# A Mamba, attention and expert kernel: a gate product and two step products in other slots, the input statistics on ScalarE, and other shares of the first attention maxima

## What was changed

The second gate product (g = 1) goes from unit 12 to unit 6, in bank ROW as before. Step product 2 is written to SIDE instead of ROW, and product 3 goes to unit 12 behind it. The mean and variance of the input rows of chunks 2 to 7 are taken by ScalarE, with accumulating Copy and Square passes in units 6 and 7, instead of by VectorE in unit 8; the rows are loaded one unit earlier. In attention head 1 has 7 early maxima and head 2 has 13, in place of 16; nine jobs are added beside others in heads 0 and 1. Head 0's first maxima are written to their final place without a copy. GpSimd fills the ones of the keys (32 x 12288 bf16) before it waits for the values, not after.

```diff
-GATE_UNITS = 12, 12, 8, 3
+GATE_UNITS = 12, 6, 8, 3
 GATE_BANKS = SIDE, ROW, ROW, ROW
-GATE_ORDER = 3, 2, 0, 1
+GATE_ORDER = 3, 1, 2, 0
...
# SyncE, by unit
+                if s == 4:
+                    load_x(c + 2)
...
-                if s == 5:
-                    load_x(c + 2)
...
# GpSimd
-                nc.gpsimd.tensor_tensor(shift[:, X0, :], mv[:, X0, :, 0], minus, ALU.mult)...
+                nc.gpsimd.tensor_tensor(shift[:, X0, :], mv[:, X0, :, 0], minus if c < 2 else powers[:, 3, :], ALU.mult)...
...
# VectorE, by unit
-                if s == 8 and c + 2 < NCH:
-                    input_statistics(c + 2)
...
-                if s == 8 and c + 2 < NCH:
-                    variances()
...
# ScalarE
+            def input_means(c):
+                act.wait_ge(x_in, 16 * c)
+                act.wait_ge(shift_ready[X0], c)
+                act.wait_ge(xT_ps, KT * c)
+                for t in range(TT):
+                    nc.scalar.activation(xm[:, t, :], tokens_in(c)[:, t, :], ACT.Copy, scale=-float(D) ** -1.5,
+                                         accum_out=mv[:, X0, t, 0:1]).then_inc(means_ready, 1)
+
+            def input_variances(c):
+                act.wait_ge(means_ready, TT * (c - 1))
+                for t in range(TT):
+                    last = nc.scalar.activation(xm[:, t, :], tokens_in(c)[:, t, :], ACT.Square, scale=float(D) ** -0.5,
+                                                bias=mv[:, X0, t, 0:1], accum_out=mv[:, X0, t, 1:2])
+                last.then_inc(var_ready[X0], 1)
...
+                if s == 6 and c + 2 < NCH:
+                    input_means(c + 2)
+                if s == 7 and c + 2 < NCH:
+                    input_variances(c + 2)
...
                 if s == 11 and front:
-                    step_value(c + 1, 2, ROW)
+                    step_value(c + 1, 2, SIDE)
...
# TensorE, step_input
-                if c and j == 3:
-                    pe.wait_ge(abs_done, CT * c + 2)
-                    pe.wait_ge(relu_done, CT * c + 2)
+                if c and j >= 2:
+                    pe.wait_ge(abs_done, CT * c + j)
+                    pe.wait_ge(relu_done, CT * c + j)
...
# TensorE, state_row
-                if state in (12, 13) and front:
-                    pe.wait_ge(abs_done, CT * (c + 1) + 1 + 2 * (state - 12))
-                    pe.wait_ge(relu_done, CT * (c + 1) + 1 + 2 * (state - 12))
+                if state == 12 and front:
+                    pe.wait_ge(abs_done, CT * (c + 1) + 1)
+                    pe.wait_ge(relu_done, CT * (c + 1) + 1)
...
# TensorE, by unit
                 if s == 11 and front:
-                    step_input(c + 1, 2, ROW)
+                    step_input(c + 1, 2, SIDE)
+                if s == 12 and front:
                     step_input(c + 1, 3, SIDE)
...
# attention
-FIRST_ROWS_JOB = 7
+FEWER_EARLY = {1: 7, 2: 13}
+FEWER_AHEAD = {0: 7, 1: 7}
+DOUBLED = {0: 6, 1: 3}
+def early_jobs(b):
+    return FEWER_EARLY.get(b, EARLY)
+def ahead_of_rows(b):
+    return FEWER_AHEAD.get(b, ROWS_JOB)
...
# GpSimd
-            pool.wait_ge(v_in, 16)
-            value_copy(0)
-            pool.wait_ge(vh_ready, 1)
             nc.gpsimd.memset(kst[KR:P, :], 1.0).then_inc(ones_set, 1)
...
             pool.wait_ge(consts, 3 + P // VW)
-            for h in range(1, H):
+            pool.wait_ge(v_in, 16)
+            for h in range(H):
...
# VectorE
-                    dst = mx_early if n < EARLY else mx
+                    dst = mx_early if b and n < EARLY else mx
...
-                dve.wait_ge(max_done, b * MAX_JOBS + EARLY)
-                nc.vector.tensor_copy(mx[:, 0:EARLY], mx_early[:, :])
+                if b:
+                    take_maxima(b, early_jobs(b), EARLY)
+                    dve.wait_ge(max_done, b * MAX_JOBS + EARLY)
+                    nc.vector.tensor_copy(mx[:, 0:EARLY], mx_early[:, :])
...
# TensorE, one_head and ahead of it
-                jobs = [(h, n) for h, n0, n1 in ((b + 1, EARLY, MAX_JOBS), (b + 2, 0, EARLY)) if h < NB
+                jobs = [(h, n) for h, n0, n1 in ((b + 1, early_jobs(b + 1), MAX_JOBS), (b + 2, 0, early_jobs(b + 2))) if h < NB
...
                             max_job(*jobs.pop(0))
+                        if n % 4 == 0 and v < DOUBLED.get(b, 0):
+                            max_job(*jobs.pop(0))
...
-            for n in range(FIRST_ROWS_JOB + 1):
+            for n in range(early_jobs(1)):
                 max_job(1, n)
             pe.wait_ge(consts, CONSTS)
             max_to_rows(0)
-            for n in range(FIRST_ROWS_JOB + 1, FIRST_ROWS_JOB + RING):
-                max_job(1, n)
             pe.wait_ge(rows_ready, 1)
             for n in range(RING):
                 score_product(0, n)
-            for n in range(FIRST_ROWS_JOB + RING, EARLY):
-                max_job(1, n)
```

More of the change, by code:

```diff
@@ L229, in mamba_stage @@
         shift = sb("shift", [P, NORMS, TT])
-        powers = sb("powers", [P, 3, TT])
+        powers = sb("powers", [P, 4, TT])
         bank = ctx.enter_context(nc.psum_tensor("m_bank", [P, 8, CH], F32))
@@ L234, in mamba_stage @@
          consts_set, signs, diags, xT_ps, xmT_ready, inx_ps, xs_ready, conv_ps, conv_steps, conv_ready,
-         xc_ready, xp_ps, xp_ready, b_hi, b_rest, b_mid, parts_ready, dt_ps, abs_done, relu_done, exp_done, soft_ready,
+         xc_ready, xp_ps, xp_ready, means_ready, b_hi, b_rest, b_mid, parts_ready, dt_ps, abs_done, relu_done, exp_done, soft_ready,
          rows_ps, dBx_first, dBx_done, dBx_shared, dA_ready, scan_done, carry_done, hc_ready, y_added, gated,
@@ L240, in mamba_stage @@
              "consts_set signs diags xT_ps xmT_ready inx_ps xs_ready conv_ps conv_steps conv_ready "
-             "xc_ready xp_ps xp_ready b_hi b_rest b_mid parts_ready dt_ps abs_done relu_done exp_done soft_ready "
+             "xc_ready xp_ps xp_ready means_ready b_hi b_rest b_mid parts_ready dt_ps abs_done relu_done exp_done soft_ready "
              "rows_ps dBx_first dBx_done dBx_shared dA_ready scan_done carry_done hc_ready y_added gated "
@@ L263, in mamba_stage @@
         HALVES = slice(0, CT // 2), slice(CT // 2, CT)
-        CONSTS, DIAGS, OWN_LOADS = 6, CT * (TAPS + 1) + 2, 4
+        CONSTS, DIAGS, OWN_LOADS = 7, CT * (TAPS + 1) + 2, 4
         block = ctx.enter_context(nc.Block())
@@ L429, in _ @@
             nc.gpsimd.memset(carry[:, :, :], 0.0).then_inc(consts_set, 1)
-            for n, value in enumerate((EPS, -0.5, -1.0)):
+            for n, value in enumerate((EPS, -0.5, -1.0, float(D) ** 0.5)):
                 nc.gpsimd.memset(powers[:, n, :], value).then_inc(consts_set, 1)
@@ L445, in input_deviations @@
                 nc.gpsimd.tensor_tensor(var_eps[:, X0, :], var, eps, ALU.add).then_inc(var_shifted[X0], 1)
-                nc.gpsimd.tensor_tensor(shift[:, X0, :], mv[:, X0, :, 0], minus, ALU.mult).then_inc(var_shifted[X0], 1)
+                nc.gpsimd.tensor_tensor(shift[:, X0, :], mv[:, X0, :, 0], minus if c < 2 else powers[:, 3, :], ALU.mult).then_inc(var_shifted[X0], 1)
                 pool.wait_ge(var_shifted[X0], 2 * c + 2)
@@ L1247, in step_input @@
                     pe.wait_ge(parts_ready, c + 1)
-                if c and j == 3:
-                    pe.wait_ge(abs_done, CT * c + 2)
-                    pe.wait_ge(relu_done, CT * c + 2)
+                if c and j >= 2:
+                    pe.wait_ge(abs_done, CT * c + j)
+                    pe.wait_ge(relu_done, CT * c + j)
                 if b == ROW:
-                    pe.wait_ge(dBx_done, NS * (c - 1) + 12 + j // 2)
+                    pe.wait_ge(dBx_done, NS * (c - 1) + 12)
                 nc.tensor.matmul(bank[:, b, :], w_dt[DT_ROW:DT_ROW + R, j * P:(j + 1) * P],
@@ L1787, in maxima @@
                 nc.vector.tensor_copy(max_parts[:, :, 2], neg_max[:, :]).then_inc(parts_done, 1)
-                rows_job = ROWS_JOB if b else FIRST_ROWS_JOB
+                rows_job = ahead_of_rows(b)
                 for k in range(5, rows_job):
@@ L1792, in maxima @@
                 nc.vector.tensor_copy(query(b, slice(KR, KR + SPLITS)), bank[KR:KR + SPLITS, SMALL, :]).then_inc(rows_ready, 1)
-                for k in range(rows_job, EARLY):
+                for k in range(rows_job, early_jobs(b + 1)):
                     early_job(k)
@@ L1854, in one_head @@
                         if jobs:
-                            if jobs[0] == (b + 2, 0):
+                            if (b + 2, 0) in jobs[:2]:
                                 if b + 2 == FIRST_QUERIES:
```

## The computation

```python
# block 1, on LN(x)
xn = LN(LN(x)) * norm_g + norm_b
x_ssm, z = split(xn @ in_proj_w.T)                 # 512 + 512
x_ssm = silu(causal_conv4(x_ssm) + conv_b)
dt, B, C = split(x_ssm @ x_proj_w.T)               # 16, 16, 16
delta = softplus(dt @ dt_proj_w.T + dt_proj_b)
h_t = exp(delta_t * A) * h_(t-1) + (delta_t * x_t) * B_t   # scan over 4096 tokens, 512 x 16
y = (h_t . C_t + x_ssm * Dp) * silu(z)
x = x + LN(y @ out_proj_w.T + LN(x))
# block 2, on src = LN(x): full attention over the 4096 tokens, then the experts
q, k, v = src @ Wq + bq, src @ Wk + bk, src @ Wv + bv
a = LN(src + softmax(q k^T / 4) v @ Wo + bo)
y = LN(a + sum over the top 2 of 8 experts of gate * (relu(a @ W1 + b1) @ W2 + b2))
x = x + LN(y)
```

## The kernel as it stood

| | us |
|---|---|
| median of the runs | 1617.36 |
| profiled execution, its own time | 1631.18 |
| its span on the slowest core | 1629.5 |
| VectorE busy in the span | 1354.7 (83%) |
| TensorE busy | 1306.5 (80%) |
| ScalarE busy | 993.1 (61%) |
| GpSimd busy | 869.1 (53%) |
| all scans (L721, 512) | 621.7, idle before them 8.0 |
| all maxima (L1751, 512) | 326.1 |

### One profiled run, no edit

One profiled execution on the slowest core, in us unless ns is written; L12 is line 12 of the kernel. 1 busy time (PEld: TensorE's weight loads), 2 busy tenths in 40 slices (PEclk: granted clock), 3 DMA queues, 4 the chain that ended last, 5 costly groups with the idle time before them and its releaser, 6 DMA issues. The chain is left out here.

```text
span 1629.5 us, 23394 instructions; the slowest of 8 cores (1610.6 to 1629.5 us)
## 1 busy us (share of the span) xinstructions
PE 1306.5 (80%) x8610; PEld 529.2 (32%) x8610; DVE 1354.7 (83%) x1725; ACT 993.1 (61%) x1713; POOL 869.1 (53%) x450
## 2 busy tenths in 40 slices
PE   7665867767767767877867547899999999989997
PEld 4221322322322322322322113423333333327664
DVE  5998998998998998998999999588988988922113
ACT  6566577677667667668668446336767767771110
POOL 3777788888888888888878887230000000000001
PEclk9785887987987986896897768869999999999887
DMA  4122332332342333243332232695211112000000
GB/s 126 41 74 51 75 78 70 78 108 69 77 108 71 79 102 76 73 104 79 73 93 76 83 103 88 176 254 149 49 37 39 29 31 40 1 1 1 0 0 13
DMA packets 58434, 117.11 MB, mean 72 GB/s; under 512 B 6872, under 2 KB 30912, under 8 KB 56880
## 3 DMA queue, kind: packets, MB, share of 16 engines
q1 hardware_dynamic: 57168, 113.23, 27.6%
q0 software_dynamic: 432, 1.57, 0.3%
q10 hardware_dynamic: 720, 0.82, 0.2%
HBM read 94.89 MB, written 20.71 MB: 71 GB/s over the span
## 5 line engine op out<-in xcount | busy, mean ns | idle before, releaser
L573 POOL TENSOR_TENSOR mamba_hc<-mamba_hs,first_c_rows 128x2048 f32<-128x2048 f32 x128 | 588.9, 4601 | 78.9 <-DVE mamba_hs L721 48.3
L721 DVE TENSOR_TENSOR_SCAN mamba_hs<-m_bank,mamba_carry,mamba_dBx 128x512 f32<-128x512 f32 x512 | 621.7, 1265 | 8.0 <-issue 5.7
L1023 ACT ACTIVATE m_bank<-mamba_delta,mamba_small 128x512 f32<-128x512 f32 x512 | 352.8, 690 | 287.4 <-DVE mamba_hs L721 283.5
L1726 ACT ACTIVATE attention_probs<-attention_bank 128x512 f32<-128x512 f32 x512 | 267.9, 602 | 129.1 <-PE attention_bank L1809 129.1
L683 DVE TENSOR_TENSOR mamba_dBx<-m_bank,mamba_dx 128x1536 f32<-128x1536 f32 (+1 forms) x127 | 245.7, 1934 | 29.2 <-PE m_bank L1281 29.2
L1303 PE MATMUL m_bank<-mamba_hc,mamba_ident 32*32 32x512 f32 x4096 | 174.7, 714 | 67.8 <-POOL mamba_hc L573 67.5
L1651 POOL COPY attention_vh<-attention_vtok 128x512 f32<-128x512 f32 x16 | 9.8, 613 | 349.0 <-PE attention_bank L1831 327.8
L1751 DVE TENSOR_REDUCE attention_mx<-attention_bank 128x1 f32<-128x512 f32 x256 | 162.8, 721 | 21.0 <-PE attention_bank L1817 21.0
L1751 DVE TENSOR_REDUCE attention_mx_early<-attention_bank 128x1 f32<-128x512 f32 x256 | 163.3, 685 | 12.9 <-PE attention_bank L1817 9.6
L1817 PE MATMUL attention_bank<-attention_kst,attention_qst 96*128 96x512 bf16 x384 | 150.1, 394 | 3.8 <-DVE attention_mx L1751 3.5
L1809 PE MATMUL attention_bank<-attention_qst,attention_kst 99*128 99x512 bf16 x384 | 143.2, 382 | 3.4 <-ACT attention_probs L1726 3.0
(11 more groups left out here) (241 smaller groups left out, 1796.3 us busy)
## 6 DMA issues: line engine op xcount, KB each, us to landing
first_c_rows<-rows_scratch SPq DMA_DIRECT2D x64, 512.0 KB, 4.7
mamba_b_rows<-rows_scratch SPq DMA_DIRECT2D x80, 256.0 KB, 6.1
k_scratch<-mamba_k_parts SPq DMA_DIRECT2D x48, 128.0 KB, 7.0
attention_kst<-k_scratch SPq DMA_DIRECT2D x12, 384.0 KB, 4.8
src_scratch<-mamba_srcc SPq DMA_DIRECT2D x8, 512.0 KB, 2.6
attention_vtok<-v_scratch SPq DMA_DIRECT2D x1, 4096.0 KB, 21.0
own_w<-in_W SPq DMA_DIRECT2D x2, 2048.0 KB
own_w<-in_W SPq DMA_DIRECT2D x8, 512.0 KB
```

The lines of the kernel that those rows point to most:

```text
L573: nc.gpsimd.tensor_tensor(hc[:, u % 2, 0:tiles, :], hs[:, u % 2, 0:tiles, :], c_rows[:, n % C_SLOTS, u % C_GROUP:u % C_GROUP + 1, :].broad ...
L721: nc.vector.tensor_tensor_scan(hs[:, u % 2, ct, :], bank[:, DA_BANKS[n % 2], :], dBx[:, u % 2, ct, :], carry[:, u % NS, ct:ct + 1], ALU.mu ...
L1023: nc.scalar.activation(bank[:, DA_BANKS[n % 2], :], delta[:, c % 2, ct, :], ACT.Exp, scale=a_neg[:, ct, s:s + 1]).then_inc(dA_ready, 1)
L1726: nc.scalar.activation(probs[:, n // 2 % NP, n % 2, :], bank[:, SCORES + n % RING, :], ACT.Exp, scale=float(HD) ** -0.5).then_inc(exp_done, 1)
```

## A guess before measuring

VectorE was taken to set the pace in the scan stage. Row waits 20, unit 6 minus 4, statistics 4 and attention 3 summed to 23 us saved, about 1594 us, 80% range 1579 to 1608.

## Timing with the edit

Run time went down by 1.1%.

The changed kernel takes 1600.43 us (median) where the kernel before takes 1620.88 us beside it: ratio 0.9886, 95% interval 0.9864 to 0.9909, or 18 us less. The forecast was 1594 us, 23 us less.

What follows compares the result with a forecast made beforehand.

Steps and rivals of the forecast that it cites:

- Two row waits per chunk, 20 us to be had: Scan stage, inputs of states 13 and 14: waits of 1.43 and 2.78 us shrink to 1.2, about 20 us over seven chunks.
- The gate product: TensorE, unit 12: the 6.60 us block of both gate products, ahead of the row product, is halved.
- The price in unit 6, 4 us: Added gate product in unit 6: the row of state 8 may come 0.5 us late in eight chunks, minus 4 us.
- The statistics, 0.6 us a chunk and not the 1.7 that VectorE is spared: Input statistics leave VectorE in six chunks; ScalarE's silu and table loads limit the gain to 0.6 us a chunk, 4 us.
- Attention, 3 us: Attention's start: nine maxima leave, three lose 2.6 us beside GpSimd's memset, nine jobs come back in heads 0 and 1; net 3 us.
- The other side: Scan stage: unit-6 product and serial step products create new 4 us row waits a chunk; 1618 us or more; no separate chance.

## Afterwards

### Why the prediction was right, and in which terms it was wrong

**The outcome.** The kernel is 18 us faster (ratio 0.9886, 0.9864 to 0.9909), within the forecast range, 5 us short of the 23 forecast. The main cause is the second gate product's move out of unit 12: with that edit alone the scan stage, from the first scan to the last, takes 954.0 us instead of 969.0, and the kernel 0.9915 of its time (0.9865 to 0.9964). The second cause is GpSimd's fill of the ones: with it put back behind the wait for the values the changed kernel's ratio is 0.9937 instead of 0.9886. The statistics gave about 3 us, and the new order of the step products cost 4 to 6 us of the scan stage. That the total missed by only 5 us is in part luck: the largest term gave 10.4 us in six of its seven chunks instead of 18, and attention twice what it was put at.

**Two row waits per chunk, 20 us to be had.** In the chunk read (chunk 3, core 4) VectorE had waited for TensorE's row product at the inputs of states 13 and 14, 1.43 and 2.78 us. The forecast let the first wait vanish and left 1.2 us of the second, 3 us less in each of seven chunks. The waits were the right place: in the same chunk the changed kernel waits for the row of state 13 no more and 1.13 us for that of state 14. This term was mis-sized all the same: the time from the input of state 12 to that of state 14 fell by 10.4 us in six chunks where 18 had been forecast for these six. The failing step is that both waits were taken as separate sums that add. They hang on one chain: step product 3, ScalarE's step value 3, gate product, the sum of the unit before, row product. Its end sets the input of state 14 whatever VectorE waited for before. The new order of the step products starts that chain no earlier. ScalarE's second pass of step value 3, before and changed:

```profile
500.34 0.68 ACT L941 ACTIVATE mamba_delta<-m_bank,mamba_small 128x512 f32<-128x512 f32 x1
```

```profile
491.15 0.68 ACT L954 ACTIVATE mamba_delta<-m_bank,mamba_small 128x512 f32<-128x512 f32 x1
```

It ends 9.2 us after the input of state 12 was begun in the kernel before (at 491.79) and 9.8 us after it in the changed kernel (at 482.07). The saved 1.43 us come back as a wait of 1.22 us for ScalarE and as more waiting for the row of state 14. With the step products changed alone, that row's wait grew to 3.01 us in the chunk read and the scan stage to 973.5 us; with only the step products put back in the changed kernel, the scan stage fell from 957.5 to 951.5 us. Moving two of ScalarE's exponentials out of the way changed nothing (0.9886), so its queue in unit 12 is not the limit alone.

**The gate product.** The forecast took half of a block of 6.60 us, 3.3 us, out of the way of the row. The chain from the start of the gate block to that of the row product shrank by 2.4 us: it took 7.60 us before (501.17 to 508.77) and takes 5.20 (491.98 to 497.18). The row product of the kernel before:

```profile
508.77 0.39 PE L1281 MATMUL m_bank<-mamba_b_parts,mamba_select 96*128 96x512 bf16 x1
```

What remains of the block is 3.75 us of 4 matmuls, or 0.94 us each, and the sum behind it takes 1.59 us instead of 1.14. In unit 6 four such matmuls take 1.88 us. The granted clock is 0.50 of full speed (1.2 GHz) over the four that remain in unit 12, and 1.00 (2.4 GHz) in unit 6, in the changed kernel on core 4 (us, busy times, then PEclk):

```profile
491.90:495.80 3.90, 3.82 (x20) 1.32 (x36) 2.68 (x3) 3.13 (x6) 3.90 (x3) 0.50 0.40 131
445.10:447.00 1.90, 1.90 (x19) 0.66 (x27) 1.90 (x3) 1.18 (x2) 1.29 (x2) 1.00 0.68 144
```

In the kernel before, the clock rose while the second four of the block ran; they took the other 2.85 us:

```profile
504.90:507.80 2.90, 2.90 (x21) 0.92 (x31) 1.51 (x2) 0.60 (x1) 2.90 (x1) 0.63 0.13 45
```

So the move took away the faster half: 2.4 us out of the chain, against 1.88 us of TensorE's time in unit 6. TensorE had waited 1.45 us just ahead of the product in unit 12.

**The price in unit 6, 4 us.** Too high. The forecast put 0.5 us of waiting for a row on each of eight chunks. Where nothing else disturbs it, unit 7, from the input of state 7 to that of state 8, takes 6.47 us a chunk with the gate product in unit 6 and 6.36 without: 0.11 us, or 0.9 in eight chunks. The sums over six chunks scatter more than that. Unit 7 is 3.5 us longer in the changed kernel, but 0.9 us with the same scan stage and only GpSimd's fill put back, 1.3 us with the gate product moved alone, and 1.4 us with only the step products changed, where unit 6 has no gate product. A part of it came with the statistics, whose passes on ScalarE the forecast had fitted into waiting time without asking for their data: in chunk 5 unit 7 takes 6.78 to 7.45 us (medians over the cores) in the four kernels that have them and 6.36 to 6.73 in the four that have not. On core 3 in chunk 5 of the changed kernel ScalarE stood 2.26 us for the load of the input rows, and the scans then 1.69 us for ScalarE:

```profile
686.03 0.69 ACT L1036 ACTIVATE m_bank<-mamba_delta,mamba_small 128x512 f32<-128x512 f32 x1 [0.34 <-DVE mamba_hs L721]
688.98 0.42 ACT L869 ACTIVATE mamba_xm<-mamba_xin 128x256 f32<-128x256 f32 x1 [2.26 <-DMA mamba_xin<-in_x]
```

**The statistics, 0.6 us a chunk and not the 1.7 that VectorE is spared.** Right in size, apart from the waits for data just named; no run moved the statistics alone. Unit 9, from the input of state 9 to that of state 10, in which VectorE had taken the statistics, fell by 2.8 us in six chunks (63.3 to 60.5), 0.5 us each, and 0.91 us of VectorE idle stand where the statistics stood. On ScalarE 4.5 us lie between two decay factors (table load 1.28, silu 1.91, table load 1.28), and they set the next scan. The Trainium skill, ScalarE: Activation LUTs, section "What ACT_TABLE_LOAD costs", gives 1283 ns for the load and a drain of about 1380 ns beside it. The trace agrees with the first and not with the second: the load starts within 0.02 us of the end of the decay factor ahead of it, the silu 1.30 us after the load's start, and the measurement decides.

**Attention, 3 us.** Right in direction, at half the size: it was 6.0 us against one execution of the kernel before, and 4 against two others with the same attention code (456.5 and 456.1 us, where the changed kernel takes 452.0). The forecast read one core, where GpSimd's fill held up VectorE for 2.6 us. On four other cores the fill met a cast and held it for 9.7 to 10.4 us, because the values, which started the fill, landed at another moment. With the fill moved alone the stretch from the last scan to the last exponential took 453.8 us in the median, 4.2 less than before, and the full change 452.0. How the last 1.8 us divide between head 0's missing copy and the smaller number of early maxima wasn't tried. The Trainium skill, SBUF — State Buffer, section "Who interferes with whom", says that VectorE's two-port copies and casts and GpSimd's instructions exclude one another for a whole instruction, and that reductions are not in it. This case's trace agrees: a cast of 128x4 elements that takes 0.17 us elsewhere took 9.89 us and ended with the 10.33 us fill, and nine reductions from PSUM beside the same fill took 5.63 us, 0.63 each, as elsewhere.

**The other side.** The forecast's rival, new waits of 4 us a chunk from the unit-6 product and the serial step products, was half right: the serial order of the step products does give back what it saves and some 0.6 us a chunk more (from the input of state 12 to that of state 14, 92.1 us in six chunks instead of 88.5 with the old order), and the product in unit 6 costs 0.11 us. Together that is under 1 us a chunk and not 4.

### What to carry to other kernels

Before waits are added up as gains, follow each to the chain that ends it: a wait ahead of another on the same engine is worth something only if the second one's releaser also comes earlier. Take what can be moved out of that chain first, and size it by what the chain loses: here half of a 6.60 us block was worth 2.4 us, as the half that stayed ran at a granted clock of 0.50. A long fill by GpSimd belongs beside work that VectorE does from PSUM, started by nothing that lands at a varying moment; and a stall that depends on such a moment has to be read on every core, since the slowest one is timed.

### What was not expected of the hardware

- A cast of 128x4 elements, 0.17 us by itself, took 9.9 us beside a fill of 10.33 us, on four of eight cores of the kernel before, and on the others not: which VectorE instruction meets the fill is decided by when a 4 MB load lands (17.5 to 19.0 us after GpSimd began to wait on these four, 20.1 to 23.1 on the others). With the same attention code and other edits in the scan stage it was two cores in one execution and none in another.
- Four matmuls of one shape took 3.75 us in one unit and 1.88 in another of the same chunk, at granted clocks of 0.50 and 1.00. Taking four of eight out of a block left the rest at 0.50 to their end.
- An accumulating pass over 128x256 elements on ScalarE is two instructions, 0.40 us and an accumulator read of 0.19 us, and four passes take 1.7 us for the means; four statistics instructions of VectorE on the same rows took 1.40 us.
